# Mixing weights on a second DMA queue, masking shared between VectorE and GpSimd, and the second spread moved into the mixing

**Profiler page.** The page is one execution under the profiler, slowest core; times in us unless marked ns, Lnnn a source line. Parts: engine busy times, 40 slices in busy tenths (PEclk is TensorE's granted clock), DMA queues, the critical chain, the costliest instruction groups (busy, mean ns, idle before and its releaser), DMA issues.

```text
span 177.4 us, 2853 instructions; the slowest of 8 cores (175.2 to 177.4 us)
## 1 busy us (share of the span) xinstructions
PE 160.4 (90%) x995; PEld 137.8 (78%) x995; DVE 126.8 (71%) x261; ACT 90.2 (51%) x164; POOL 61.4 (35%) x66
## 2 busy tenths in 40 slices
PE   7749999999999999999999999999999999997720
PEld 7647876998998888888888899998898878765400
DVE  0658597986877656197797547396998788887663
ACT  3604468538655471359355443134877956544520
POOL 2019069751344945155274216031315420000001
PEclk9985999999999999999999999999999999999985
DMA  5995795413276101999968533000000512000001
GB/s 162 194 281 188 206 332 195 175 19 108 57 278 200 61 0 22 328 290 314 360 184 279 182 119 116 4 4 2 0 0 0 173 69 59 0 4 0 0 0 59
DMA packets 9518, 22.28 MB, mean 126 GB/s; under 512 B 1568, under 2 KB 1952, under 8 KB 9504
## 3 DMA queue, kind: packets, MB, share of 16 engines
q1 hardware_dynamic: 9360, 22.04, 39.4%
q10 hardware_dynamic: 144, 0.07, 0.1%
HBM read 21.84 MB, written 0.26 MB: 125 GB/s over the span
## 4 chain that ended last, share of the span: by engine, by line
PE 68%; issue 17%; DMA 5%; DVE 5%; ACT 2%; SPq 1%; POOLq 0%; POOL 0%; DVEq 0%
PE ring L1165 13%; PE ring L1162 13%; PE ring L1161 12%; PE acc L1153 5%; PE acc L1154 5%; PE acc L1155 5%; DMA raw_gu<-mask_dram 5%; PE acc L1200 3%; PE acc L1172 2%; PE acc L1217 2%; PE ring L1178 1%; PE acc L1207 1%; DVE stats L757 1%; ACT y L580 1%; PE acc L1165 1%
## 5 line engine op out<-in xcount | busy, mean ns | idle before, releaser
L426 POOL TENSOR_TENSOR wgu_lo<-raw_gu,wgu_hi 128x512 fp32r<-128x512 f32 x18 | 28.9, 1606 | 35.7 <-ACT wgu_hi L530 35.7
L1162 PE MATMUL ring<-xT_hi,wgu_lo 128*128 128x256 f32 (+1 forms) x120 | 35.6, 318 | 0.0
L1161 PE MATMUL ring<-xT_hi,wgu_hi 128*128 128x256 f32 (+1 forms) x120 | 35.6, 318 | 0.0
L420 POOL TENSOR_TENSOR rstd<-var_eps,minus_half 128x1 f32<-128x1 f32 x19 | 11.0, 579 | 56.1 <-DVE var_eps L764 28.4
L1161 PEld LDWEIGHTS ring<-xT_hi,wgu_hi 128*128 128x128 f32 x120 | 22.8, 190 | 2.1 <-ACT xT_hi L524 0.2
L1162 PEld LDWEIGHTS ring<-xT_hi,wgu_lo 128*128 128x128 f32 x120 | 22.8, 190 | 1.9
L827 DVE TENSOR_TENSOR wgu_lo<-raw_gu,wgu_hi 128x512 fp32r<-128x512 f32 x18 | 17.8, 989 | 9.0 <-ACT wgu_hi L530 9.0
L530 ACT CAST wgu_hi<-raw_gu 128x1024 fp32r<-128x1024 f32 x21 | 21.9, 1047 | 4.0 <-DMA raw_gu<-ffn_gu_dram 4.0
L1165 PE MATMUL ring<-xT_lo,wgu_hi 128*128 128x256 f32 (+1 forms) x120 | 23.5, 318 | 0.0
L558 ACT CAST g_hi<-prod 128x256 fp32r<-128x256 f32 (+2 forms) x17 | 8.0, 470 | 30.3 <-DVE prod L910 30.3
L847 DVE TENSOR_TENSOR wd_lo<-raw_d,wd_hi 128x512 fp32r<-128x512 f32 x16 | 20.7, 1301 | 0.0
(11 more groups left out here) (207 smaller groups left out, 334.6 us busy)
## 6 DMA issues: line engine op xcount, KB each, us to landing
raw_gu<-ffn_gu_dram SPq DMA_DIRECT2D x22, 512.0 KB, 4.8
raw_d<-ffn_d_dram SPq DMA_DIRECT2D x22, 256.0 KB, 4.9
x<-x_in_dram SPq DMA_DIRECT2D x4, 256.0 KB, 6.7
raw_gu<-mask_dram SPq DMA_DIRECT2D x4, 256.0 KB, 6.4
raw_gu<-w_mix_dram SPq DMA_DIRECT2D x4, 256.0 KB, 9.0
raw_gu<-w_qkv_dram SPq DMA_DIRECT2D x1, 768.0 KB, 4.3
bo<-b_o_dram SPq DMA_DIRECT2D x1, 256.0 KB, 3.0
raw_gu<-w_o_dram SPq DMA_DIRECT2D x1, 256.0 KB, 4.6
```

The lines of the kernel that those rows point to most:

```text
L420: G.tensor_tensor(rstd[:, e:e + 1], var_eps[:, e:e + 1], minus_half[:], ALU.pow).then_inc(rstd_ready, 1)
L426: G.tensor_tensor(lo[:, 0].rearrange("p k m -> p (k m)"), raw_gu[:, r, 0:KC * P], f32(hi[:, 0].rearrange("p k m -> p (k m)")), ALU.subtrac ...
L1161: nc.tensor.matmul(dst, w[0], m[0], start=start and q == 0, stop=False)
L1162: nc.tensor.matmul(dst, w[late], m[1 - late], start=False, stop=False)
```

**Old kernel.**

| | before |
|---|---|
| device time, median of 3 runs | 180.37 us (179.48 to 180.46) |
| the profiled execution's own time | 179.3 us |
| its span on the slowest core (core 3) | 177.4 us |
| spans of the eight cores | 175.2 to 177.4 us |
| mean granted TensorE clock, core 3; all cores | 0.965; 0.965 to 0.989 |
| TensorE busy | 160.4 us, 90% of the span |
| VectorE, ScalarE, GpSimd busy | 126.8, 90.2, 61.4 us |
| share of TensorE in the chain that ended last | 68% |

**Computes.**

```python
def _L0_attn_ref(data, weight, mask):
    block_mask = mask.reshape(nb, BLOCK_H, kb, BLOCK_W).astype(jnp.float32).sum(axis=(1, 3)) > 0
    elem_mask = jnp.repeat(jnp.repeat(block_mask, BLOCK_H, axis=0), BLOCK_W, axis=1)
    w_masked = weight * elem_mask.astype(weight.dtype)
    return jnp.einsum('bsk,nk->bsn', data, w_masked)
...
x = x + _layernorm(_L0_attn_ref(_layernorm(x, axis=-1), L0_attn_weight, L0_attn_mask), axis=-1)
x = x + _layernorm(_L0_ffn_ref(_layernorm(x, axis=-1), ...), axis=-1)
x = x + _layernorm(_L1_attn_ref(_layernorm(x, axis=-1), ...), axis=-1)
x = x + _layernorm(_L1_ffn_ref(_layernorm(x, axis=-1), ...), axis=-1)
```

**Modification.** Four things are moved, and the computation is the same. The four transfers of mixing weights are issued by ScalarE, behind the identity, and no longer by SyncE behind the masks. VectorE masks chunks 2 and 3, GpSimd chunks 0 and 1. VectorE's list at the start has another order: the sums of masks 2 and 3 come after the first keep_blocks, and centre(2) and centre(3) after all the low parts. TensorE does the second spread after the high products of chunk 0, with the idle matmuls of both places ahead of it, and the low products of chunk 1 before the high ones of chunk 2.

```diff
@@ -381,8 +381,6 @@
             load_x(1)
             for k in range(KC):
                 sp.dma_start(maskb[:, k], mask[:, k]).then_inc(mask_loaded[k], 16)
-            for k in range(KC):
-                sp.dma_start(stage[:, k], w_mix[:, k]).then_inc(mix_loaded[k], 16)
             load_x(2)
             load_x(3)
             load_ffn(0)
@@ -478,8 +476,8 @@
             pool.wait_ge(ones_set, 1)
             for b in range(P // BLK):
                 G.memset(ones_blk[b * BLK:(b + 1) * BLK, b * BLK:(b + 1) * BLK], 1.0).then_inc(ones_set, 1)
-            for k in range(KC):
-                mask_chunk(k)
+            mask_chunk(0)
+            mask_chunk(1)
             root("mix", 0)
             root("mix", 1)
             gate_low(0)
@@ -581,6 +579,8 @@
                              scale=1.0 if name == "in0" else rstd[:, e:e + 1]).then_inc(y_ready, 1)
 
             S.dma_start(ident[:], identity).then_inc(ident_loaded, 16)
+            for k in range(KC):
+                S.dma_start(stage[:, k], w_mix[:, k]).then_inc(mix_loaded[k], 16)
             act.wait_ge(half_set, 1)
             S.activation(act_scratch[:], minus_half[:], ACT.Silu)
             act.wait_ge(ident_loaded, 16)
@@ -867,6 +867,15 @@
                 V.tensor_scalar(keep[:, 2 * h:2 * h + 2], acc[:, 2 + h, 0:2 * D // BLK].rearrange("p (k b) -> p k b", k=2),
                                 0.0, None, ALU.is_gt).then_inc(keep_ready, 1)
 
+            def mask_chunk(k):
+
+                dve.wait_ge(keep_ready, k // 2 + 1)
+                dve.wait_ge(mix_loaded[k], 16)
+                dve.wait_ge(masked, k)
+                V.tensor_tensor(masked_w[:, k].rearrange("p (b c) -> p b c", c=BLK),
+                                stage[:, k].rearrange("p (b c) -> p b c", c=BLK),
+                                keep[:, k].unsqueeze(2).broadcast_to([P, D // BLK, BLK]), ALU.mult).then_inc(masked, 1)
+
             def mix_low(k):
                 dve.wait_ge(mix_hi_ready, k + 1)
                 V.tensor_tensor(chunk(wide_lo, k), masked_w[:, k], f32(chunk(wide_hi, k)),
@@ -882,19 +891,22 @@
 
             centre(0)
             centre(1)
-            for h in range(2):
-                for k in range(*HALVES[h]):
-                    sum_blocks(k)
+            sum_blocks(0)
+            sum_blocks(1)
+            xT_low(T_IN0, 0, ring[:, 0])
             keep_blocks(0)
-            xT_low(T_IN0, 0, ring[:, 0])
+            xT_low(T_IN0, 1, ring[:, 1])
+            sum_blocks(2)
+            mix_low(0)
+            sum_blocks(3)
+            mix_low(1)
             keep_blocks(1)
-            xT_low(T_IN0, 1, ring[:, 1])
-            mix_low(0)
-            mix_low(1)
+            mask_chunk(2)
+            mask_chunk(3)
+            mix_low(2)
+            mix_low(3)
             centre(2)
-            mix_low(2)
             centre(3)
-            mix_low(3)
             dve.wait_ge(aggr_done, TT)
             e = NORM["in0", 0]
             V.tensor_scalar(eps_mix[:], mv[:, e:e + TT, 1], EPS, EPS, ALU.add, ALU.mult).then_inc(eps_mix_ready, 1)
@@ -1265,14 +1277,13 @@
             keep_warm(WARM_START, ring[:, 2])
             pe.wait_ge(ones_set, 1 + P // BLK)
             spread_blocks(0)
-            keep_warm(WARM_START, ring[:, 2])
+            keep_warm(2 * WARM_START, ring[:, 2])
+            mix_chunk_high(0)
             spread_blocks(1)
-            keep_warm(WARM_START, ring[:, 2])
-            mix_chunk_high(0)
             mix_chunk_high(1)
             mix_chunk_low(0)
+            mix_chunk_low(1)
             mix_chunk_high(2)
-            mix_chunk_low(1)
             mix_chunk_high(3)
             mix_chunk_low(2)
             mix_chunk_low(3)
```

**Predicted.** TensorE is busy almost without a gap from the mixing on, so the mixing, started by the masks, sets the end. Later start 1.0, masking -0.4 and centring 0.5 make 1.1 us slower: 181.5 us, range 178.2 to 183.7.

**After the run.** Slower: a run takes 2.1% more time than it did.

The changed kernel takes 184.45 us (median) against 180.16 us for the kernel before, which has one run more than in the table above: 4.3 us slower by the medians. The ratio is 1.0209, 95% interval 1.0174 to 1.0244, so about 2.1%. The ratios leave out executions in which the cores of one die ran at a lower clock, or that took over 1.5% more than the fastest of their kernel: one of four here (197.86 us; without it the median is 184.32 us), and, for the second reason alone, the five slowest of the ten with half of the weights on ScalarE's queue.

The account below looks back on a forecast made before the run.

Parts of the forecast that it names:

- The mechanism of the late start: Before the mixing: two queues share engines evenly, so nearly all weights, 2.1 MB with the inputs, go before mask 1 lands.
- the landing of mask 1 on the slowest core: Second mask's arrival before the first spread: 10.7 us at 197 GB/s plus some 1.5 us start, about 12 us.
- first matmul 1 us later: Start of the mixing: first matmul at about 15.3 us against 14.36 us before, entered as 1.0 us slower.
- The chain from mask 1 to the first matmul: From mask 1's sum to the mixing: 2.66 us plus the 0.68 us product of xT_low ahead of keep_blocks(0).
- The clock and the mixing: TensorE idles at least 2.08 us before the spread, so its clock stays low: 0.47 us a matmul against 0.23 us.
- the shorter masking on GpSimd: In the mixing: two masks on VectorE take some 2 us off GpSimd's 4.96 us, but gain only 0.4 us.
- The later centring of tiles 2 and 3: Behind the mixing: centring these tiles after all weight splits costs about 0.5 us.
- The forecast's way to a faster kernel: Masks keep pace, mask 1 by 9 us, clock stays up, mixing ends 2.5 us earlier: 177.9 us; chance of faster 0.32.

**Why the prediction was too small.**

The main cause of the 4.3 us: four transfers, 1 MB of weights, travel beside the inputs and masks that the first step needs, so that the mixing starts later, 2.2 us in the mean of the cores and 4.6 us on the slowest. With these transfers alone moved in the kernel before it took 185.31 us against 180.25 us; with them alone put back in the changed kernel it took 181.66 us instead of 184.45 us. The prediction had 181.5 us and at most 183.7 us.

**The mechanism of the late start was right.** The prediction said that the two queues share the engines evenly and that the second mask ("mask 1") so waits for nearly all weights; it had the kernel 1.1 us slower and gave a slower kernel a chance of 0.50. When the same bytes were interleaved on a single queue the kernel took 183.29 us, and its mask 1 came at 12.06 us in the mean of the cores, against 12.45 us in the changed kernel and 8.90 us before. The eight cores together moved 1594 GB/s in the first 12 us before and 1509 GB/s after; without the core that was served worst after, core 5, it was 1385 and 1406 GB/s. The Trainium skill, DMA: Bandwidth & Descriptors, section "Issuing engines are not separate DMA queues", states that DMAs started by different engines run on the same 16 DMA engines and interleave; these rates agree with it.

**The step that failed is the landing of mask 1 on the slowest core, estimated at 12 us.** It took the rate of one core, 197 GB/s, near the mean of all. As a mean over the cores the landing was good: 12.45 us. But the time is that of the slowest core, and the cores were served unevenly: core 5 moved 103 GB/s in the first 12 us and had mask 1 at 15.16 us. The step also set a landing that is good for a mean core against the start of the slowest core before, 14.36 us, where the mean core began at 13.81 us. So the term "first matmul 1 us later" measured 2.2 us in the mean of the cores and 4.6 us on the slowest. Over the executions the slowest core was 2.8 us above the mean of the cores after the change and 1.2 us before it; with all weights on the second queue and the centring put back it was 2.0 us. One core's rows cannot show the unevenness, but those of all eight cores before do: mask 1 was summed between 7.00 and 10.02 us there.

**The chain from mask 1 to the first matmul**, estimated at 3.34 us, took 3.52 us in the mean and 3.76 us on the slowest core. The 24 idle matmuls now stand in one block behind the spread. On the slowest core they ran at the low clock in 2.75 us, until 19.17 us, while the first weight chunk was ready at 18.62 us.

**The clock and the mixing.** The prediction kept the clock low in the mixing, and gave the shorter masking on GpSimd 0.4 us. On the slowest core TensorE was idle for 2.90 us before the spread, and the idle matmuls behind it did run at half clock. But the clock rose right behind them: the first mixing matmul took 0.63 us and the second 0.40 us, and the mixing 6.34 us instead of 7.65 us on the slowest core of before. So 1.3 us came back there, most of it by the clock, 0.97 in this stretch against 0.73. In the mean of the cores it was 0.16 us: four of the eight had kept the full clock there before, and the mean clock of the stretch was 0.90 both times.

**The later centring of tiles 2 and 3**, forecast at 0.5 us behind the mixing without a row for it, is a second term that was too small: the stretch behind the mixing grew by 1.4 us in the mean and 1.8 us on the slowest core. The centring makes part of it. Moving it back in the changed kernel shortened the stretch by 0.9 us, lengthened the mixing by 1.1 us, with TensorE idle up to 1.24 us for the last low part, and gave 183.85 us, which cannot be told from 184.45 us. Moving it late in the kernel before cost nothing in the time, 180.38 against 180.25 us. What VectorE has more to do than before in this stretch are the two masked chunks, 1.52 us; that these make the rest is argued from the traces and was not run by itself.

**What stays open.** With the weights put back behind the masks 1.4 us are left over the kernel before. In the profiles of the two, in the mean of the cores, the first matmul is 0.5 us later, as GpSimd waits for weight chunk 0 (on core 3 until 12.36 us, with TensorE idle for 4.43 us). The mixing takes 1.3 us more, at a clock of 0.76 against 0.90, and the stretch behind it 0.8 us more. How much of this is the clock and how much the two masks and the new order on VectorE the runs do not part. Why a few cores are served so much worse than the others is open too.

**The forecast's way to a faster kernel**, mask 1 by 9 us and a mixing 2.5 us earlier, did not come about in any variant. With the weights behind the masks, mask 1 was there at 9.16 us in the mean, and the first matmul started at 14.3 us; with half of the weights behind them, in the quickest execution, it was 10.51 and 14.07 us. The kernel before starts at 13.81 us. Masks and weights are needed together, and as far as the bandwidth is fixed one waits for the other. The order of arrival decides only which.

**What to carry to other kernels.**

Where the first stage is bound by what its loads can move, as here, do not count on another queue for bandwidth: here it only moved bytes ahead of those that were needed first. Count what has to land before the first dependent step, in the order in which it will land, and expect the other queue to take its share. In a program on several cores, size such a term on the core that is served worst and not on the mean, because uneven sharing goes into the time; and before a producer is speeded up, look at whether its partner operand can be there sooner.

**What the runs showed of the hardware that was not expected.**

Eight cores that load at once can be served very unevenly. Core 5 moved 103 GB/s over the first 12 us at a DMA busy share of 0.74, and core 4 in the same execution 228 GB/s at 0.80. With the weights moved to the second queue and nothing else changed, three cores moved 112 to 134 GB/s and the other five 190 to 216. With all transfers on one queue no core was below 158 GB/s. A busy share alone does not say that bytes move.

Issuing transfers is not always cheap for the engine that does it. The four issues of weights held ScalarE from 1.17 to 6.60 us on core 5, and its table load began at 6.63 us where it had begun at 1.16 us; the four issues of masks took SyncE 6.94 us there, where they had taken 1.84 us before the change. The same section of the Trainium skill's page DMA: Bandwidth & Descriptors calls the issuing engine's time usually small relative to the DMA; here it was 5.43 us for four transfers of 12.5 us each (median). It was not on the path there, as x 1 landed only at 7.66 us and mask 1 at 15.16 us.

GpSimd's masking took 1.05 us a chunk in the changed kernel, where VectorE's two-operand work hardly overlapped it, and 1.04 to 1.50 us in the kernel before, beside the splits; a low part of a weight chunk on VectorE took 0.68 us alone and up to 1.32 us there. The Trainium skill, SBUF — State Buffer, section "Who interferes with whom", has a VectorE instruction with two SBUF inputs and a GpSimd instruction that reads SBUF exclude each other; these durations agree with it.
